# Recurrent attention on eight cores: one transposing DMA for both tiles of a set, and a compare-and-branch with a prefetch hint at the end

**Profile.** How to read it: one execution, slowest core, us unless ns; L and a number is a source line. 1 busy time by engine, 2 the same in 40 slices (tenths; PEclk the granted TensorE clock), 3 DMA queues, 4 the chain that set the end, 5 groups by cost and what they waited for, 6 DMA issues and landing times.

```text
span 163.2 us, 3665 instructions; the slowest of 8 cores (160.4 to 163.2 us)
## 1 busy us (share of the span) xinstructions
PE 125.7 (77%) x1374; PEld 63.5 (39%) x1374; DVE 90.6 (56%) x296; ACT 103.1 (63%) x125; POOL 67.6 (41%) x154
## 2 busy tenths in 40 slices
PE   7993489588966079879998787798999898879510
PEld 7981244324431033434453332433434543343310
DVE  6659859876455501475678766445455249512440
ACT  3155576446969133969998874676899399967000
POOL 7776646653625814266934993010323024200000
PEclk9999656758999755999999999999999999999855
DMA  5896000332220231202320224310110200100100
GB/s 132 236 284 229 20 6 0 72 72 48 52 50 4 57 80 24 48 4 50 75 60 14 51 61 99 74 28 0 34 20 0 48 4 4 38 12 6 32 0 18
DMA packets 23432, 8.77 MB, mean 54 GB/s; under 512 B 20141, under 2 KB 22957, under 8 KB 23406
## 3 DMA queue, kind: packets, MB, share of 16 engines
q1 hardware_dynamic: 23118, 8.29, 21.4%
q10 hardware_dynamic: 288, 0.16, 0.4%
HBM read 3.67 MB, written 0.13 MB: 23 GB/s over the span
## 4 chain that ended last, share of the span: by engine, by line
PE 31%; issue 18%; DVE 15%; POOL 14%; DMA 7%; SPq 7%; ACT 3%; POOLq 1%; DVEq 0%; ACTq 0%
PE f_pq L2458 25%; PE f_sc L2458 6%; SPq L1816 6%; DMA f_q_oth<-f_s_q 3%; DMA f_k_oth<-f_s_k 3%; POOL f_qn L2307 3%; POOL f_s_q L1762 3%; POOL f_s_q L1764 3%; ACT f_e_sb L2438 3%; DVE f_qko L1911 2%; DMA f_q_later<-f_s_q 2%; SPq L1824 2%; DVE f_vo L1913 1%; DVE f_x_sb L2140 1%; POOL f_qko L2328 1%
## 5 line engine op out<-in xcount | busy, mean ns | idle before, releaser
L2438 ACT ACTIVATE f_e_sb<-f_sc 128x1536 f32<-128x1536 f32 (+1 forms) x63 | 88.1, 1442 | 31.3 <-PE f_sc L2458 31.1
L2458 PE MATMUL f_pq<-f_e_sb,f_vo 128*18 128x256 f32 (+3 forms) x560 | 40.2, 397 | 0.4 <-ACT f_e_sb L2438 0.2
L2458 PE MATMUL f_sc<-f_q_oth,f_k_oth 32*128 32x256 f16 x280 | 20.7, 275 | 9.8 <-DMA f_q_later<-f_s_q 6.4
L2022 DVE RECIPROCAL f_rden<-f_pq 128x20 f32<-128x20 f32 (+1 forms) x20 | 5.5, 274 | 30.1 <-PE f_pq L2458 30.1
L2458 PEld LDWEIGHTS f_pq<-f_e_sb,f_vo 128*18 128x18 f32 (+3 forms) x560 | 13.1, 102 | 15.7 <-issue 9.7
L2458 PE MATMUL f_pq<-f_late_s,f_o_t 128*128 128x170 f32 (+3 forms) x80 | 16.4, 331 | 2.0 <-DVE f_o_t L2008 1.9
L2458 PEld LDWEIGHTS f_sc<-f_q_oth,f_k_oth 32*128 32x128 f16 x280 | 7.4, 92 | 24.0 <-issue 16.8
L2458 PEld LDWEIGHTS f_pq<-f_late_s,f_o_t 128*128 128x128 f32 x80 | 12.1, 207 | 11.2 <-issue 9.3
L2458 PE MATMUL f_pq<-f_e_sb,f_v 128*9 128x256 f32 (+2 forms) x192 | 15.3, 444 | 0.6 <-DVE f_res L2026 0.6
L2328 POOL TENSOR_TENSOR f_qko<-f_qko,f_reso 128x160 f32<-128x160 f32 x7 | 3.7, 522 | 27.6 <-DVE f_reso L2026 27.6
L2008 DVE COPY f_o_t<-f_pq 128x256 f32<-128x256 f32 x20 | 8.4, 421 | 7.8 <-PE f_pq L2458 7.6
(11 more groups left out here) (198 smaller groups left out, 183.2 us busy)
## 6 DMA issues: line engine op xcount, KB each, us to landing
f_late_s<-in_late SPq DMA_DIRECT2D x1, 1017.0 KB, 11.5
f_x_sb<-in_x SPq DMA_DIRECT2D x1, 512.0 KB, 8.8
f_xt<-in_x_t SPq DMA_DIRECT2D x1, 512.0 KB, 9.9
f_q_oth<-f_s_q SPq DMA_TRANSPOSE x28, 2.4
f_x_sb<-in_x SPq DMA_DIRECT2D x2, 128.0 KB, 5.2
f_x_sb<-in_x SPq DMA_DIRECT2D x1, 256.0 KB, 5.1
f_xt<-in_x_t SPq DMA_DIRECT2D x1, 256.0 KB, 5.3
f_k_oth<-f_s_k SPq DMA_TRANSPOSE x14, 2.4
```

The costliest lines, as they stand in the source:

```text
L2022: steps.done(dve.reciprocal(over, wide[:, :, :, w - 1]))
L2438: act.activation(e_sb[:, i % LOTS, 0:n, :], sc[:, bank:bank + n, :], ACT.Exp, scale=1.0 / (Q_SCALE * K_SCALE)).then_inc(exp_done, 1)
L2458: return pe.matmul(out_, l, r, start=start, stop=stop)
```

**Old kernel.**

| | before |
|---|---|
| median of 3 executions | 166.66 us (166.14 to 168.41) |
| the profiled execution's own time | 165.47 us |
| its span (slowest core; cores 160.4 to 163.2) | 163.2 us |
| granted TensorE clock, that core | 0.887 |
| busy: PE, DVE, ACT, POOL | 125.7, 90.6, 103.1, 67.6 us |
| transposing DMAs, issues: queries of others, keys, later own queries | 28, 14, 4 |
| last instruction that writes a tile (the flag) | starts 157.64 us |

**Task.**

```python
def step(carry, i):                       # three iterations
    qp = qcur @ lq_w.T + lq_b;  kp = k_full @ lk_w.T + lk_b;  vp = v_full @ lv_w.T + lv_b
    sq = _ln(qp, lnc_w) * tscale;  sk = _ln(kp, lnd_w)          # norm over the 8 columns of a head
    probs = softmax(where(in_win, sq @ sk.T * inv_sqrt_e, -inf))
    iter_out = where(in_win, probs @ vp, 0)
    diff = mean(abs(iter_out - prev))                           # over the whole batch
    converged = (diff < thr + fac * diff) & (i > 0)
    ...                                                         # qcur + iter_out, window and temp follow diff
xn = _layernorm(x)                                              # x: (8, 256, 128), 16 heads of 8
s = attention(xn) @ Wo.T + bo
g = _silu(ffn(xn))                                              # a 1-of-64 choice in each of 8 blocks
return x + s * g
```

**Modification.** The slots of queries and keys of another batch row are padded to 12 heads a tile, so that both tiles lie as one row of column groups, and one transposing DMA turns them all; the turned tiles are stored tile by tile (`QT * G` groups of 128 columns) and read through a rearranged view. Semaphore counts follow. The lag of the norms behind an update falls from 6 lots to 3, and several side tasks stand at other lots. At the end each engine marks a place for a branch hint, waits for the flag and loads it within its own program, ahead of the block's closing barrier; behind that, a compare-and-branch on each engine goes to `done` or to `general`.

```diff
+PH = 4 * GO
-PROJECT_AT = {2: 1, 3: 3, 4: 12, 5: 19, 6: 26, 7: 28}
-OWN_AT = {('r', 0): 4, ('x', 0): 31, ('lr', 0): 32, ('lg', 0): 34, ('lg', 1): 35, ('f', 0): 37, ('h', 0): 38, ('f', 1): 39, ('h', 1): 40, ('f', 2): 41, ('h', 2): 45, ('f', 3): 46, ('h', 3): 48, ('rs', 0): 49}
+PROJECT_AT = {2: 1, 3: 3, 4: 12, 5: 21, 6: 25, 7: 29}
+OWN_AT = {('r', 0): 7, ('x', 0): 32, ('lr', 0): 33, ('lg', 0): 34, ('lg', 1): 35, ('f', 0): 38, ('h', 0): 39, ('f', 1): 40, ('h', 1): 41, ('f', 2): 46, ('h', 2): 48, ('f', 3): 49, ('h', 3): 50, ('rs', 0): 52}
-NORMS_AT, NORMED = ordered(3, 6)
+NORMS_AT, NORMED = ordered(3, 3)
...
-        s_k = sb("s_k", [P, KBUF, (QT * OH + 2) * SLOT], F16)
+        s_k = sb("s_k", [P, KBUF, QT * PH * SLOT], F16)
-        q_later = sb("q_later", [P, ITERS - 1, GQ, T], F16)
-        q_oth = sb("q_oth", [P, 2 * (B - 1), GO, T], F16)
-        k_oth = sb("k_oth", [P, B - 1, GO, T], F16)
+        q_later = sb("q_later", [P, ITERS - 1, QT * GQ, P], F16)
+        q_oth = sb("q_oth", [P, 2 * (B - 1), QT * GO, P], F16)
+        k_oth = sb("k_oth", [P, B - 1, QT * GO, P], F16)
...
+        def learn(eng):
+
+            hints.append((eng, eng.mark_branch_hint_location()))
+            eng.wait_ge(decided, 1)
+            eng.reg_load(failed[eng.engine], flag[0:1, 0:1])
...
             def turn_queries(qi):
                 r, b = QUERIES[qi]
-                groups = GQ if b == 0 else GO
                 sp.wait_ge(q_split, qi + 1)
-                for q in range(QT):
-                    at = q * heads_of(b) * SLOT
-                    sp.dma_start_transpose(queries_of(r, b)[:, :, q * P:(q + 1) * P],
-                                           s_q[:, qi % QBUF, at:at + groups * P])\
-                      .then_inc(q_turned[qi % QBUF], 16)
+                sp.dma_start_transpose(later_queries(r, b), s_q[:, qi % QBUF, 0:QT * (GO if b else GQ) * P])\
+                  .then_inc(q_turned[qi % QBUF], 16)
 
             def turn_keys(b):
                 sp.wait_ge(k_split, b)
-                for q in range(QT):
-                    at = q * OH * SLOT
-                    sp.dma_start_transpose(keys_of(b)[:, :, q * P:(q + 1) * P],
-                                           s_k[:, (b - 1) % KBUF, at:at + GO * P])\
-                      .then_inc(k_turned[(b - 1) % KBUF], 16)
+                sp.dma_start_transpose(k_oth[:, b - 1], s_k[:, (b - 1) % KBUF, :]).then_inc(k_turned[(b - 1) % KBUF], 16)
...
-                steps.done(dve.scalar_tensor_tensor(flag[:, :], flags[:, 3:4], flags[:, 4:5], flags[:, 6:7], ALU.is_lt,
-                                                    ALU.max))
-                steps.wait()
+                dve.scalar_tensor_tensor(flag[:, :], flags[:, 3:4], flags[:, 4:5], flags[:, 6:7], ALU.is_lt,
+                                         ALU.max).then_inc(decided, 1)
...
+            learn(pe)
-    return sems
+    return sems, hints
...
-        sems = straight(nc, flag, x, x_t, fcols, consts, wts, late, m2, hit, out)
-        premises_failed = nc.values_load(flag[0:1, 0:1])
-        with nc.If(premises_failed):
-
-            nc.clear_and_free_semaphores(sems)
-            nc.all_engine_barrier()
-            general(...)
+        failed = nc.alloc_registers("failed")
+        sems, hints = straight(nc, flag, failed, x, x_t, fcols, consts, wts, late, m2, hit, out)
+        outer = nc.cur_bb.parent
+        for eng, hint in hints:
+            eng.br_eq(failed[eng.engine], 0, "done", "general").branch_hint(hint)
+        nc.switch_bb("general", parent=outer)
+        nc.clear_and_free_semaphores(sems)
+        nc.all_engine_barrier()
+        general(...)
+        nc.br("done")
+        nc.switch_bb("done", parent=outer)
```

More of the change, by code:

```diff
@@ L1563, in _, with straight @@
                 by_token(i)
-def straight(nc, flag, x, x_t, fcols, consts, wts, late, m2, hit, out):
+def straight(nc, flag, failed, x, x_t, fcols, consts, wts, late, m2, hit, out):
     sems = []
@@ L1697, in straight @@
             sem(n) for n in ("sc_full", "exp_done", "pv_done", "o_copied", "task_full", "task_used"))
-        sums_ready, xn_ready, gate_ready, ge_ready, gated, xg_ready, lr_ones = (
-            sem(n) for n in ("sums_ready", "xn_ready", "gate_ready", "ge_ready", "gated", "xg_ready", "lr_ones"))
+        decided, sums_ready, xn_ready, gate_ready, ge_ready, gated, xg_ready, lr_ones = (
+            sem(n) for n in ("decided", "sums_ready", "xn_ready", "gate_ready", "ge_ready", "gated", "xg_ready", "lr_ones"))
+        hints = []
+        def learn(eng):
+            hints.append((eng, eng.mark_branch_hint_location()))
+            eng.wait_ge(decided, 1)
+            eng.reg_load(failed[eng.engine], flag[0:1, 0:1])
         block = ctx.enter_context(nc.Block())
@@ L1729, in bank, with later_queries, keys_of, in_slots @@
             return pq[:, BANK_OF[task], :]
+        def later_queries(r, b):
+            return q_later[:, r - 1] if b == 0 else q_oth[:, r * (B - 1) + b - 1]
         def queries_of(r, b):
+            if r == 0 and b == 0:
+                return qk_own[:, :, 0, :].rearrange("p g (q t) -> p g q t", q=QT)
+            return later_queries(r, b).rearrange("p (q g) t -> p g q t", q=QT)
+        def keys_of(b):
             if b == 0:
[L1734 to L1738, removed]
+                return qk_own[:, :, 1, :].rearrange("p g (q t) -> p g q t", q=QT)
+            return k_oth[:, b - 1].rearrange("p (q g) t -> p g q t", q=QT)
+        def in_slots(v, b):
+            return v[:, 0:QT * (H if b == 0 else PH) * SLOT].rearrange("p (q h x) -> p q h x", q=QT, x=SLOT)\
+                [:, :, 0:heads_of(b), :]
+        def split_slots(steps, v, b, values, keys):
+            eng = steps.eng
+            v = in_slots(v, b)
+            values = values.rearrange("p (q h c) -> p q h c", q=QT, c=CD)
+            if keys:
+                high, low = v[:, :, :, 0:2 * CD].rearrange("p q h (a z) -> p q h a z", a=2), v[:, :, :, 2 * CD:3 * CD]
+            else:
+                high = v[:, :, :, 0:4 * CD].rearrange("p q h (a z) -> p q h a z", a=2)[:, :, :, :, 0:CD]
+                low = v[:, :, :, CD:2 * CD]
+            steps.done(eng.tensor_copy(high, values.unsqueeze(3).to_broadcast([P, QT, heads_of(b), 2, CD])))
+            steps.wait()
+            return eng.tensor_tensor(low, values, high[:, :, :, 0, :], ALU.subtract)
         def slots(v):
@@ L1833, in _ @@
             sp.dma_start(out.rearrange("(n p) d -> p n d", p=P), y_new[:, :, :]).then_inc(y_stored, 16)
+            learn(sp)
             sp.wait_ge(y_stored, 16)
@@ L2153, in split_q @@
                 steps.wait()
-                split(steps, query_parts(s_q[:, qi % QBUF, 0:m * SLOT]), values).then_inc(q_split, 1)
+                split_slots(steps, s_q[:, qi % QBUF, :], b, values, False).then_inc(q_split, 1)
             for i in range(LOTS_ALL):
@@ L2189, in _ @@
                     silu()
+            learn(dve)
         @block.gpsimd
@@ L2310, in normed @@
                     if qi >= QBUF:
-                        pool.wait_ge(q_turned[qi % QBUF], 16 * QT * (qi // QBUF))
-                    split(steps, query_parts(s_q[:, qi % QBUF, 0:m * SLOT]), values).then_inc(q_split, 1)
+                        pool.wait_ge(q_turned[qi % QBUF], 16 * (qi // QBUF))
+                    split_slots(steps, s_q[:, qi % QBUF, :], b, values, False).then_inc(q_split, 1)
                 if r == 0:
@@ L2317, in normed @@
                     if b > KBUF:
-                        pool.wait_ge(k_turned[(b - 1) % KBUF], 16 * QT * ((b - 1) // KBUF))
-                    split(steps, key_parts(s_k[:, (b - 1) % KBUF, 0:m * SLOT]), values).then_inc(k_split, 1)
+                        pool.wait_ge(k_turned[(b - 1) % KBUF], 16 * ((b - 1) // KBUF))
+                    split_slots(steps, s_k[:, (b - 1) % KBUF, :], b, values, True).then_inc(k_split, 1)
             def update(u):
@@ L2357, in _ @@
                     weigh()
+            learn(pool)
         @block.scalar
@@ L2453, in _ @@
                     act.activation(ge[:, :, :], gate[:, :, :], ACT.Exp, scale=-1.0).then_inc(ge_ready, 1)
+            learn(act)
         @block.tensor
@@ L2541, in scores @@
                         qi = QUERIES.index((r, b))
-                        pe.wait_ge(q_turned[qi % QBUF], 16 * QT * (qi // QBUF + 1))
+                        pe.wait_ge(q_turned[qi % QBUF], 16 * (qi // QBUF + 1))
                         if r == 0:
-                            pe.wait_ge(k_turned[(b - 1) % KBUF], 16 * QT * ((b - 1) // KBUF + 1))
+                            pe.wait_ge(k_turned[(b - 1) % KBUF], 16 * ((b - 1) // KBUF + 1))
                 for k in range(QT):
@@ L2548, in scores @@
                         rows = slice(SLOT * (h % 4), SLOT * (h % 4) + SLOT)
-                        last = mm(sc[:, at + j, k * T:(k + 1) * T], keys_of(b)[rows, h // 4, k * P:(k + 1) * P],
-                                  queries_of(r, b)[rows, h // 4, :])
```

(15 more changed lines are left out.)

**Outcome.** Slower: a run takes 331.9% more time than it did.

The changed kernel takes 720.52 us (median of 10 executions, 718.24 to 750.04). Against the kernel before in executions of the same sessions the ratio is 4.319, with a 95% interval of 4.296 to 4.341. Beside these runs the kernel before had a median of 170.54 us with some disturbed executions in it, which the ratio leaves out.

What follows compares the result with a forecast made beforehand. Up to about 60 us, how soon queries and keys are turned, through SyncE's serial issues, sets the order. Savings of 2.2 + 1.5 + 4 + 1 + 2 = 10.7 us, cut to 8.2 by TensorE's fill, give 158.5 us, range 154.5 to 162.8.

Steps and rivals of the forecast that it cites:

- that the straight program still decides for itself: At the closing branch: taken for granted, not stated; only savings in the program ahead of the general one were priced.
- worst case: Issue grows to 2.5 us for six groups, TensorE's fill absorbs the earlier start, the end's fetch stays: 165 us.
- The merged DMA: SyncE's transposing issues halve, so pairs land sooner: 2.2 us at the first set, 1.5 us of later key waits.
- The shorter lag: GpSimd starts the later queries before 52.10 us, saving 4 of the 6.4 us that TensorE waited for them.
- The small terms: Two waits near 128 and 143 us give back 1 us; TensorE takes back a fourth of the front's gain.
- two late waits: Waits near 128 and 143 us, claimed to give back 1 us together.
- the front's gain: Gain up to about 60 us; nearly full from 60 to 140 us, TensorE takes an estimated fourth of it back.
- The end: After the barrier, 4.9 us of flag load and branch; loading inside each program and fetching ahead save 2 us.

**Why the prediction was wrong.**

I forecast 158.5 us, faster by over 2% with a chance of 0.83; the kernel takes 720.52 us. Point by point:

- **The step that failed: that the straight program still decides for itself.** My sum moved the terms of one path, and its worst case (165 us) was that path with no gain. The diff has `('r', 0): 4` become `('r', 0): 7`, and I read the table of lots as times only. That task writes the weights by which TensorE turns the first unit of outputs (eight heads of the core's own row) into their query update, at lot 5. With the task moved behind it, the first turn reads zeros, the first eight heads of each core's own row get no update, the mean change between iterations falls below the limit (on core 0 0.01015 against 0.01102, where it was 0.01126 against 0.01113, as worked out from the reference), the flag becomes 1 and the general program runs for 560 us. **This is the main cause of the measured time:** with this lot alone changed in the kernel before, it took 727.39 us against 166.59; with this lot alone put back in the changed kernel, it took 162.54 us; with the lot left at 7 and only the comparison with the limit taken out of the flag, it took 162.79 us.
- **No semaphore shows such a fault.** TensorE's turn and the task run in the order of each engine's program whichever comes first, so no engine waits longer and nothing hangs. The trace shows it only as an order: TensorE reads `f_late_s` for the first turn at 32.93 us, and VectorE copies the weights into it at 36.54. That the turn read zeros and the mean fell by as much as worked out is argued from this order and the arithmetic; that the moved task and the one comparison make the time is measured.
- **The merged DMA: the mechanism was right.** I took an issue of 1.3 us and a landing after 2.7 us for six column groups; the trace of the changed kernel has 1.21 to 1.34 us for most issues (single ones took up to 2.04) and a median of 2.7 to 2.8 us to the landing. The first set's scores started 2.3 us sooner than the keys had landed before, where I took 2.2. The term was mis-sized: I gave the merger 3.7 us, and with one DMA for each tile again, under the other changes and with the lot put back, the kernel took 169.26 us against 162.54, 6.7 us more. The Trainium skill, page DMA: Bandwidth & Descriptors, section DMA Transpose (X-bar), lets the plain transposing DMA be issued from Sync or Scalar only. The traces agree as far as they go: all of them are issued by SyncE, one behind the other.
- **The shorter lag: right in kind.** I took 4 of the 6.4 us that TensorE waited for the later queries. The wait fell to 2.7 us, 3.7 less. But the terms don't add up as I added them: with the lag of 6 lots put back, the kernel with its lot at 4 took 177.67 us, 15.1 more than with a lag of 3, while the kernel before, which has that lag, takes 166.6 to 166.9. In the slowest cores' traces 6.0 us of this are waits for turned data, and 8.6 us are a longer busy time of TensorE for the same 1,374 matmuls, at a granted clock of 0.845 instead of 0.907. That this comes of side tasks placed for a lag of 3 is likely, but no run moved them back.
- **The small terms.** I took 1 us from two late waits for the queries of other rows; on the slowest cores such waits fell from 1.9 to 1.1 us. And I took 2.5 us off the sum where the rule that I gave, a fourth of the front's gain (7.7 us, or 8.7 with the late waits), makes 1.9 to 2.2.
- **The end: mis-sized.** I took 2 us for loading the flag early and for the hint. With the lot put back, the kernel took 162.54 us with the new end and 163.41 us with the end of before, and the intervals overlap. From the flag's start to the end of the span core 0 needs 5.7 us with either end, and 5.8 us in the kernel before. The loads moved ahead of the barrier, but what ends the span is TensorE's compare-and-branch, which takes 4.03 us with its hint 2.9 us ahead of it while the other engines take under 0.1 us. In the changed kernel, where the branch went the other way, to the program that lies next, TensorE took it in 82 ns. The Trainium skill, page Runtime: NRT & Kernel Launch, section Instruction fetch mechanics, says that a taken branch to a target outside the page window forces a fetch before execution goes on. By that rule the jump to `done`, over the whole general program, waits and the step into `general` doesn't; TensorE's rows agree, with 4.03 us for the one and 0.08 us for the other; the other four engines jumped to `done` in under 0.1 us, which the rule alone does not explain. The saving can be had: one of 32 such branches of TensorE took 0.48 us, and its core ended 2.2 us after the flag. Why that one was short, and 31 with a hint 2.8 to 3.2 us ahead took 3.90 to 4.28 us, was not tried.
- **What of the 8.2 us arrived.** With the lot put back the kernel is 4.1 us faster than before in the same session (162.54 against 166.59), half of the gain that I forecast. Nothing that these runs can tell came from the end. On core 0 TensorE's waits for turned data fell from 11.7 us to 4.2 us and the span from 161.1 to 156.3. The time is that of the slowest core, though, and cores differ: in the same execution core 1 waited 4.3 us in one stretch for keys, behind an issue of 3.04 us where core 0's took 1.21, and its span is 161.7. What lengthened that issue was not tried.

**What to carry to other kernels.**

A table that says where a task stands is a statement about data as well as about time: for every task that a diff moves, look up the first reader of what it writes before pricing anything else. Where a kernel falls back to a slow program on a flag, price the flag turning as a way of its own, above all where its comparison holds by a per cent or two, as here, where it sums a part of what the reference sums; the fallback made a fault in the data visible as time only. And two gains in one diff need not have prices of their own: taking the merged DMA or the shorter lag back here cost 6.7 and 15.1 us, each more than the 4.1 us that all of the change had gained over the kernel before.

**What the runs showed of the hardware.**

- A transposing DMA of 128 x 768 16-bit values issues in the same 1.2 us as one of 128 x 384, and lands 2.7 to 2.8 us after its issue begins instead of 2.4; 128 x 1024 takes 1.24 us and 3.0 to 3.1 us. These are medians: with the lot put back, the longest issue of six groups took 3.71 us and the longest landing 5.8 us (core 2).
- A compare-and-branch that is taken, over the general program, took TensorE 3.90 to 4.28 us on 31 of 32 cores in four traces and 0.48 us on one, and 0.07 to 0.09 us on the four other engines. A prefetch hint 2.9 us ahead of TensorE's branch changed the kernel's time by less than the runs can tell (162.54 us with it, 163.41 without).
- Where the kernel with a lag of 6 waited 6.0 us longer, TensorE's busy time for the same matmuls rose by 8.6 us over the span. The granted clock was 0.50 to 0.64 from 100 to 108 us, behind a stretch with some idle time; a stretch of the kernel with a lag of 3 that was busy for 3.08 of 4 us passed at 1.00. That the waits lowered the clock is argued, not shown. The Trainium skill, page TensorE: Matmul & The Clock Gate, section The HAM clock gate, has the throttled state as the default and activity as what lifts it; the trace agrees, with the clock at 0.50 behind idle time and back at 1.00 from 112 us on, after TensorE had been busy without a gap since 100 us.
